# Three products of rounded halves in place of fp32 matmuls in two attention sums

**Trace summary.** One profiled execution on the slowest core, in us unless ns is written; L12 is line 12 of the kernel. 1 busy time (PEld: TensorE's weight loads), 2 busy tenths in 40 slices (PEclk: granted clock), 3 DMA queues, 4 the chain that ended last, 5 costly groups with the idle time before them and its releaser, 6 DMA issues.

```text
span 893.7 us, 17044 instructions
## 1 busy us (share of the span) xinstructions
PE 853.5 (96%) x6333; PEld 800.6 (90%) x6333; DVE 693.2 (78%) x1827; ACT 506.3 (57%) x1138; POOL 366.3 (41%) x377
## 2 busy tenths in 40 slices
PE   8889999999999999999999999999999999999864
PEld 8888999999999999999999999999999999999753
DVE  5838788797878879787887978787897878778523
ACT  3444756657475665746566574657557465754522
POOL 1633345444434544443454444245443434542211
PEclk9999999999999999999999999999999999999977
DMA  6010111011111101111110111111001110000000
GB/s 218 25 48 25 48 48 46 3 48 49 48 48 48 48 4 46 48 50 48 48 49 15 35 48 48 49 48 48 26 25 48 49 48 25 1 24 2 0 24 23
DMA packets 26816, 36.34 MB, mean 41 GB/s; under 512 B 864, under 2 KB 18160, under 8 KB 26736
## 3 DMA queue, kind: packets, MB, share of 16 engines
q1 hardware_dynamic: 26736, 35.27, 12.1%
HBM read 26.88 MB, written 8.39 MB: 39 GB/s over the span
## 4 chain that ended last, share of the span: by engine, by line
PE 80%; DVE 14%; issue 2%; ACT 2%; POOL 1%; DMA 0%; POOLq 0%; DVEq 0%
PE sums L1067 42%; PE proj L1033 27%; DVE prob L733 6%; PE rows L1050 4%; DVE hn L913 3%; DVE z L749 2%; PE turn L1086 2%; PE turn L1019 2%; PE turn L1122 2%; PE rows L1042 1%; DVE elu L760 1%; ACT xl L404 1%; DVE rz L747 1%; DMA x_in<-in_x 0%; DVE halves L669 0%
## 5 line engine op out<-in xcount | busy, mean ns | idle before, releaser
L1067 PE MATMUL sums<-y,prob 128*128 128x129 f32 x2048 | 258.0, 278 | 5.7 <-DVE prob L733 4.0
L1067 PEld LDWEIGHTS sums<-y,prob 128*128 128x128 f32 x2048 | 242.3, 192 | 14.9 <-DVE prob L733 7.7
L1067 PE MATMUL sums<-xl,prob 128*128 128x256 f32 (+1 forms) x1024 | 234.4, 382 | 6.7 <-DVE prob L778 5.0
L733 DVE SCALAR_TENSOR_TENSOR prob<-rows,r,mask 128x512 f32<-128x512 f32 x320 | 223.6, 743 | 2.4 <-PE rows L1050 2.3
L1067 PEld LDWEIGHTS sums<-xl,prob 128*128 128x128 f32 x1024 | 190.1, 191 | 35.0 <-issue 5.6
L1033 PE MATMUL proj<-w,hT 128*128 128x264 f32 (+2 forms) x1152 | 157.8, 293 | 3.7 <-POOL hT L346 3.0
L1033 PEld LDWEIGHTS proj<-w,hT 128*128 128x128 f32 x1152 | 147.2, 194 | 6.3 <-POOL hT L346 3.4
L346 POOL TENSOR_TENSOR hT<-whole,hT 128x512 fp32r<-128x512 f32 x62 | 78.1, 1281 | 167.9 <-ACT hT L419 167.9
L404 ACT COPY xl<-proj 128x258 f32<-128x258 f32 (+2 forms) x256 | 95.2, 372 | 65.0 <-PE proj L1033 62.2
L355 POOL TENSOR_TENSOR y<-xl,y 128x512 f32<-128x512 f32 x64 | 71.4, 1146 | 139.2 <-ACT y L432 139.2
L346 POOL TENSOR_TENSOR h2T<-whole,h2T 128x512 fp32r<-128x512 f32 x64 | 82.2, 1284 | 79.4 <-ACT h2T L419 79.3
(11 more groups left out here) (99 smaller groups left out, 1027.9 us busy)
## 6 DMA issues: line engine op xcount, KB each, us to landing
adj_in<-in_adj SPq DMA_DIRECT2D x16, 1024.0 KB, 5.1
x_in<-in_x SPq DMA_DIRECT2D x16, 512.0 KB, 3.8
out_x<-o SPq DMA_DIRECT2D x16, 512.0 KB, 2.8
prob<-in_L_gnn_W SPq DMA_DIRECT2D x1, 512.0 KB, 4.9
xl<-in_L_gnn_W SPq DMA_DIRECT2D x1, 512.0 KB, 7.4
xl<-in_L_gnn_W SPq DMA_DIRECT2D x1, 256.0 KB, 7.6
bias<-in_L_gnn_b SPq DMA_DIRECT2D x1, 256.0 KB, 7.5
bias<-in_L_gnn_b SPq DMA_DIRECT2D x1, 128.0 KB, 7.3
```

The costliest lines, as they stand in the source:

```text
L733: nc.vector.scalar_tensor_tensor(out=into[:, c, :], in0=rows_b[k][:], scalar=sc.r[:, c, i:i + 1], in1=mask[b.slot][:, c, :], op0=ALU.max, ...
L1067: last = nc.tensor.matmul(sums_b[k][:, j * n:(j + 1) * n], weight[:, c, d * P:(d + 1) * P], y(c), start=(c == 0), stop=(c == NC - 1))
```

**Old kernel.**

- median of 3 runs: 897.23 us (896.41 to 898.72)
- profiled execution, its time / its span: 895.54 us / 893.7 us
- granted TensorE clock, mean: 0.981
- PE busy: 853.5 us (96%)
- DVE busy: 693.2 us (78%)
- ACT busy: 506.3 us (57%)
- POOL busy: 366.3 us (41%)
- chain that ended last: PE 80%, DVE 14%, issue 2%, ACT 2%, POOL 1%

**Computes.**

```python
h = relu(layernorm(x))
# layer 1: 4 heads of 128 features; layer 2: 1 head of 256 features
xl = (h @ W).reshape(B, N, H, F)
e = leaky_relu(asrc[:, :, None, :] + adst[:, None, :, :], 0.2)
attn = softmax(where(mask[..., None], e, -1e9), axis=1)
out = einsum('bsdh,bshf->bdhf', attn, xl) + bias        # elu after layer 1
x = x + layer2(elu(layer1(h)))
# layer 3
h = relu(layernorm(x))
Wh = h @ W
e = leaky((Wh @ a1)[:, :, None] + (Wh @ a2)[:, None, :], 0.2)
attention = softmax(where(adj > 0, e, -9e15), axis=1)
x = x + leaky(einsum('bij,bjf->bif', attention, Wh), 0.2)
```

**Patch.** The fp32 matmuls of `sum2` and `sum3` become three fp32r products: ACT rounds the attention weights (`hi2`, `hi3`) and the scaled features (`scale2`, `scale3`), POOL makes the remainder of the weights (`lesser2`, `lesser3`), and DVE that of the features. The weights of layers 2 and 3 now share one buffer. The sums of layer 2 are made in pairs, product by product, over the two banks. The leaky output of layer 3 is one ACT instruction (`leaky_out`) in place of one on ACT and one on DVE (`leaky_sums`). DVE makes the moments of the `after` graph at the beginning of the step instead of in the middle. Instructions of ACT, DVE, POOL and PE around these are put in another order, and the elu is written in place.

```diff
+            def lesser3(s, c):
+                pool.wait_ge(hi3_made, s.tail.n * NC + (c + 1))
+                nc.gpsimd.tensor_tensor(prob3_lo[:, c, :], prob3[:, c, :], prob3_hi[:, c, :].bitcast(F32), ALU.subtract
+                                        ).then_inc(lo3_made, 1)
+
+            def lesser2(s, c):
+                pool.wait_ge(hi2_made, s.back.n * NC + (c + 1))
+                if s.tail:
+                    pool.wait_ge(sums_full, SUMS.use(s, "sum3", 1)[0] + 1)
+                nc.gpsimd.tensor_tensor(prob2_lo[:, c, :], prob2[:, c, :], prob2_hi[:, c, :].bitcast(F32), ALU.subtract
+                                        ).then_inc(lo2_made, 1)
+
...
-                if s.t == 0:
+                if s.after:
                     rstd(s.after, 0, norm1)
+                if s.tail:
+                    for c in range(NC):
+                        lesser3(s, c)
                 if s.front:
                     pool.wait_ge(r_made[0], s.front.n + 1)
-                    for h in range(HEADS):
-                        nc.gpsimd.tensor_tensor(
-                            y1[:, :, h, 0:HEAD_DIM], xl1[:, :, h * HEAD_DIM:(h + 1) * HEAD_DIM],
-                            y1[:, :, h, HEAD_DIM:HEAD_DIM + 1].to_broadcast([P, NC, HEAD_DIM]), ALU.mult
-                        ).then_inc(y1_made, 1)
+                    features1(range(HEADS) if s.t == 0 else range(1))
                 if s.t == 0:
                     split_w2_w3()
-                if s.after and s.t != 0:
-                    rstd(s.after, 0, norm1)
-                if s.tail:
-                    if s.tail.n > 0:
-                        pool.wait_ge(out_stored, s.tail.n * 16)
+                if s.back:
+                    for c in range(NC):
+                        lesser2(s, c)
+                if s.front and s.back:
+                    features1(range(1, HEADS))
+                if s.tail:
                     for a in range(2):
...
-                        nc.gpsimd.tensor_tensor(o[:, at, :], small[:, at, :], xb[s.tail.slot][:, at, :], ALU.add
+                        nc.gpsimd.tensor_tensor(o[:, at, :], o[:, at, :], xb[s.tail.slot][:, at, :], ALU.add
                                                 ).then_inc(out_made, 1)
                 if s.front:
                     if s.tail:
...
-            def low_sums(s, a):
+            def leaky_out(s, a):
 
                 use, b = SUMS.use(s, "sum3", a)
+                if a == 0:
+                    act.wait_ge(sums_free, use)
+                    if s.tail.n > 0:
+                        act.wait_ge(out_stored, s.tail.n * 16)
                 act.wait_ge(sums_full, use + 1)
-                nc.scalar.activation(small[:, 2 * a:2 * a + 2, :], sums_b[b][:].rearrange("p (c f) -> p c f", c=2),
-                                     ACT.Copy, scale=SLOPE).then_inc(small_made, 1)
+                nc.scalar.activation(o[:, 2 * a:2 * a + 2, :], sums_b[b][:].rearrange("p (c f) -> p c f", c=2),
+                                     ACT.Prelu, bias=0.0, alpha=SLOPE).then_inc(sums_free, 1)
...
-                nc.scalar.activation(xl3[:, c, 0:DIM], xl3[:, c, 0:DIM], ACT.Copy, scale=rz3[:, c:c + 1]).then_inc(y3_made, 1)
+                nc.scalar.activation(y3_hi[:, c, :], xl3[:, c, 0:DIM], ACT.Copy, scale=rz3[:, c:c + 1]).then_inc(y3_made, 1)
+
+            def hi3(s, c):
+                act.wait_ge(prob_full[2], s.tail.n * NC + (c + 1))
+                nc.scalar.copy(prob3_hi[:, c, :], prob3[:, c, :]).then_inc(hi3_made, 1)
+
+            def scale2(c):
+                nc.scalar.activation(y2_hi[:, c, :], xl2[:, c, :], ACT.Copy, scale=low2[:, c, :]).then_inc(y2_made, 1)
+
+            def hi2(s, c):
+                act.wait_ge(prob_full[1], s.back.n * NC + (c + 1))
+                if s.tail:
+                    act.wait_ge(sum3_hi_read, s.tail.n + 1)
+                nc.scalar.copy(prob2_hi[:, c, :], prob2[:, c, :]).then_inc(hi2_made, 1)
...
-                if s.back:
-                    from_proj(s, "proj2", 0, xl2[:, 0, :])
+                    exps3(s, 3)
+                if s.back:
+                    from_proj(s, "proj2", 0, xl2[:, 0, 0:DIM + 2])
+                if s.tail:
+                    hi3(s, 0)
+                    hi3(s, 1)
+                    hi3(s, 2)
                 if s.front:
                     score_exps(s.front, 0, sc1, y1[:, :, :, HEAD_DIM])
-                if s.tail:
-                    exps3(s, 3)
+                if s.back:
+                    from_proj(s, "proj2", 1, xl2[:, 1, 0:DIM + 2])
+                if s.tail:
                     scale3(s, 0)
-                if s.back:
-                    from_proj(s, "proj2", 1, xl2[:, 1, :])
-                if s.tail:
                     scale3(s, 1)
+                    hi3(s, 3)
+                if s.back:
+                    from_proj(s, "proj2", 2, xl2[:, 2, 0:DIM + 2])
+                if s.tail:
                     scale3(s, 2)
-                if s.back:
-                    from_proj(s, "proj2", 2, xl2[:, 2, :])
-                if s.tail:
                     scale3(s, 3)
                 if s.back:
-                    from_proj(s, "proj2", 3, xl2[:, 3, :])
+                    from_proj(s, "proj2", 3, xl2[:, 3, 0:DIM + 2])
...
-                if s.tail:
-                    low_sums(s, 0)
-                if s.back:
-                    score_exps(s.back, 1, sc2, xl2[:, :, DIM:DIM + 1])
-                if s.tail:
-                    low_sums(s, 1)
-                if s.back:
+                if s.back:
+                    score_exps(s.back, 1, sc2, low2[:])
                     act.wait_ge(r_made[1], s.back.n + 1)
+                    scale2(0)
+                    scale2(1)
+                if s.tail:
+                    leaky_out(s, 0)
+                    leaky_out(s, 1)
+                if s.back:
+                    scale2(2)
+                    scale2(3)
                     for c in range(NC):
-                        nc.scalar.activation(xl2[:, c, 0:DIM], xl2[:, c, 0:DIM], ACT.Copy,
-                                             scale=xl2[:, c, DIM:DIM + 1]).then_inc(y2_made, 1)
-                if s.front:
-                    elu_exp(0, SUMS.use(s, "head0", 1)[0])
+                        hi2(s, c)
                 if s.after and s.t != 0:
                     normalise(s.after, 0, norm1, x_in[s.after.slot], range(NC) if s.front else range(NC // 2, NC))
+                if s.front:
+                    elu_exp(0, SUMS.use(s, "head0", 1)[0])
...
             def layer_out(s, c):
 
                 use, k = SUMS.use(s, "sum2", c)
                 dve.wait_ge(sums_full, use + 1)
-                settle(nc.vector.reciprocal(rz2[:, c:c + 1], sums_b[k][:, DIM:DIM + 1]))
+                settle(nc.vector.reciprocal(rz2[:, c:c + 1], sums_b[k][:, DIM + 2:DIM + 3]))
                 if c == 0:
                     dve.wait_ge(xb_made, s.back.n + 1)
                 x1 = xb[s.back.slot][:, c, :]
                 nc.vector.scalar_tensor_tensor(out=x1, in0=sums_b[k][:, 0:DIM], scalar=rz2[:, c:c + 1],
                                                in1=x1, op0=ALU.mult, op1=ALU.add).then_inc(sums_free, 1)
+
+            def lesser2(s, c):
+                if s.tail:
+                    dve.wait_ge(sum3_hi_read, s.tail.n + 1)
+                dve.wait_ge(y2_made, s.back.n * NC + (c + 1))
+                nc.vector.scalar_tensor_tensor(out=y2_lo[:, c, :], in0=xl2[:, c, :], scalar=low2[:, c, :],
+                                               in1=y2_hi[:, c, :].bitcast(F32), op0=ALU.mult, op1=ALU.subtract
+                                               ).then_inc(y2_lo_made, 1)
...
-            def leaky_sums(s, a):
-                use, k = SUMS.use(s, "sum3", a)
-                dve.wait_ge(small_made, s.tail.n * 2 + (a + 1))
-                nc.vector.tensor_tensor(small[:, 2 * a:2 * a + 2, :], small[:, 2 * a:2 * a + 2, :],
-                                        sums_b[k][:].rearrange("p (c f) -> p c f", c=2), ALU.max
-                                        ).then_inc(sums_free, 1)
+            def lesser3(s, c):
+                dve.wait_ge(y3_made, s.tail.n * NC + (c + 1))
+                nc.vector.scalar_tensor_tensor(out=y3_lo[:, c, :], in0=xl3[:, c, 0:DIM], scalar=rz3[:, c:c + 1],
+                                               in1=y3_hi[:, c, :].bitcast(F32), op0=ALU.mult, op1=ALU.subtract
+                                               ).then_inc(y3_lo_made, 1)
...
+                if s.tail:
+                    settle(nc.vector.tensor_scalar(keep[:], count[s.tail.slot][:], 1.0, None, ALU.min))
+                    settle(nc.vector.tensor_scalar(empty[:], keep[:], -1.0, 1.0, ALU.mult, ALU.add))
+                if s.after:
                     moments1(s)
                     moments(0, norm1)
+                if s.t == 0:
                     first_norm(s.after)
                 if s.tail:
```

(181 more changed lines are left out.)

15 lines of the change are left out of this document (3 added, 12 removed).

**Estimate beforehand.** TensorE was taken as the bound (96% busy, 80% of the chain), DVE as full from layer 2's sums on. Per step -1.9 + 1 + 2 + 1, partly overlapping, gave +1.5 us, over 15 steps about 23: 920 us, range 880 to 945.

**Outcome.** The edit cost 9.7% of the run time.

The kernel became slower: 984.84 us median of 4 runs (981.72 to 989.94) against 897.98 us, a ratio of 1.0975 with a 95% interval of 1.0925 to 1.1025. That is 87 us; a full step in the middle takes 57.43 us on average in place of 51.95.

What follows compares the result with a forecast made beforehand.

Steps and rivals of the forecast that it cites:

- Three new waits: Against TensorE's gain, per step: ACT's rounding about 1 us, the bank wait about 2, layer 2's lower halves on DVE about 1.
- GpSimd's remainders of the attention weights: On GpSimd: the remainders were said to fit into its idle time, with no term in the sum.
- The lower halves of layer 2's features: On DVE, where it is full: about 1 us added; two leaky passes saved, but mostly where DVE waited anyway.
- ACT's rounding copies: Ahead of layer 3's sums: four weight chunks at 0.62 us, ACT idling only 1.45 us; about 1 us stays before TensorE.
- The wait of about 2 us between the pairs of layer 2's sums: DVE makes two head 1 weight chunks (1.40 us) between read-outs, the second some 0.6 us; TensorE stands about 2 us.
- TensorE's gain: Layers 2 and 3: three fp32r matmuls take 0.390 us against 0.448 for one fp32; 1.9 us a step gained.
- the moments at the front: At the beginning of the step: the moments fill an idle stretch and cost nothing.

**Why the prediction was wrong.**

The way was right, the size was not: slower by about 23 us was forecast (920 us, at most 945), and the kernel took 984.84 us, 87 us more than before. Three new waits were in its sum; the hold-up that made most of the loss was not.

**The main cause is that the new GpSimd (POOL) work holds DVE up.** The prediction disposed of it in one clause, that GpSimd's remainders of the attention weights fit into its idle time, and this is the step that failed. They do fit into GpSimd's own time (its share rose from 41% to 56%). But DVE instructions that read two tensors from SBUF, and some that read one, end only after the GpSimd instruction that was running when they began. The four instructions that make the lower halves of layer 2's features (`y_lo`) took 1.07 us each on average, and each of the 44 in the middle of the run ended 0.28 to 0.29 us after GpSimd's. With GpSimd's remainders beside them cut to 4 of 512 columns and its next work held back they took 0.48 us, and the kernel fell from 985 to 942.5 us. With the sums of layer 2 made one after another besides, it took 933.9 us, and with the same cut for layer 3 on top of that 906.7 us. So 42 and 27 of the 87 us came back when GpSimd was kept quiet beside these instructions, with what that gave back on TensorE's clock, and 9 with TensorE's order. The Trainium skill states this behaviour in SBUF — State Buffer, section "Who interferes with whom": a DVE instruction with two SBUF inputs contends with a GpSimd instruction that reads SBUF; the ports that they share are an exclusive lock, and the order of issue decides which of the two blocks. The trace agrees: the instruction with two SBUF inputs took 1.07 us beside GpSimd's and 0.48 us without.

**The lower halves of layer 2's features were put at about 1 us of DVE a step.** Alone, the four take 4 x 0.48 = 1.9 us; beside GpSimd they took 4.3. This size was guessed, though the kernel before had instructions that showed the risk. In the middle of its run its elu, with two inputs in SBUF, took 0.68 us 36 times and 1.06 to 1.33 us the 12 times that GpSimd was running beside it; and a `tensor_scalar` over 4 columns took 1.25 us beside a GpSimd instruction, and the next one, of the same shape, 0.17 us.

**ACT's rounding copies were to leave about 1 us in front of layer 3's sums.** That stretch did grow by 1.1 us, but not for this: with all of ACT's copies in place, and GpSimd's remainders of both layers cut to 4 columns and its next work held back, it was back at 7.64 us, against 7.75 before the change. What had grown was `reach`, a small DVE instruction ahead of head 0's scores, from 0.18 to 1.22 us, with GpSimd's remainders of layer 3 beside it. A right number had a wrong reason.

**The wait of about 2 us between the pairs of layer 2's sums was there, at 1.5 us** (0.30 and 1.18 us before the matmuls of the second pair, in the changed kernel as with GpSimd's remainders of layer 2 cut), yet removing it was worth little: with the four sums made one after another and nothing else changed the kernel took 977.6 us, 7 less. The wait for the late lower halves then fell on the first sum, and part of what the sums gained went to the next stretch, which grew from 14.89 to 15.81 us. With GpSimd's remainders of layer 2 cut it was worth 9 us, about 5 of them the clock's.

**The clock was not in the sum.** After the waits in layer 2's sums, in which TensorE was busy for 4.42 of 7.74 us, the granted clock fell to 0.57, between the levels of 2.4 and 1.2 GHz but mostly at the lower, for the second pair of sums. Between 300 and 800 us this cost 11.9 us, about 1.4 us a step. With the waits gone (GpSimd's remainders of layer 2 cut and the sums in turn) the same products ran at 1.00 throughout that stretch.

**TensorE's gain, put at 1.9 us a step, is real but mostly unspent.** Twelve fp32r matmuls of layer 2 advanced in 1.45 us where four fp32 ones took 1.74, which would be 2.3 us if all eight sums of a step gained as much. The prediction took the durations of two runs of matmuls, 5.38 and 3.12 us; by how far these runs advance, 5.21 and 2.96 us, the same sum gives 2.1. But with GpSimd's remainders of both layers cut and the sums in turn, the part of the step from the transposes of the mask to those that follow layer 2's sums, with the sums of layers 2 and 3 in it, took 25.78 us against 26.60 before the change, 0.8 less, and 1.1 us were given back right after it, where head 1 begins only when DVE has read out the third sum of layer 2. In that kernel the elu ahead of this read-out took 1.19 us beside a GpSimd instruction in place of 0.68, the same hold-up again; what the 0.5 us cost in time was not measured. That the moments at the front cost nothing held: the stretch with them takes 10.41 to 10.43 us in every kernel. The last 10 us (906.7 against 896.2) stay open: a full step takes 52.21 us on average against 51.95, some 4 us over 15 steps, and the rest lies outside them.

**What to carry to other kernels.**

Work moved to an idle GpSimd is not free for DVE: before pricing it, list what DVE runs at the same time, and let every instruction with two SBUF inputs, and small ones too, end no sooner than the GpSimd instruction that it meets. A DVE instruction of a few columns that takes over a microsecond in a trace is the sign to look for, and an instruction that reads one side from PSUM is the one to compare with. On a path where TensorE waits in one stretch, price the next stretch also at the lower clock level.

**What the runs showed of the hardware that was not expected.**

A DVE instruction waits for GpSimd's even when it is tiny: `reach`, 16 columns, took 1.220 us beside a GpSimd instruction of 1.3 us and 0.174 us without it. An instruction with one operand in PSUM did not wait: `prob` (an attention weight chunk), 512 columns, took 0.74 us in both kernels, also where GpSimd was running.

The wait is not confined to instructions with two SBUF inputs: `reach` reads one tensor from SBUF. The same section of the Trainium skill's page SBUF — State Buffer says that the `tensor_scalar` form, where its operands meet certain conditions, can also take the port that is shared with GpSimd, which agrees with the 1.220 us.

The clock fell within a step. In the changed kernel it stood at 1.00 from 404.44 to 424.20, fell to 0.57 for 3.95 us after a stretch in which PE was busy for 57% of the time, and was 1.00 again from 428.15 on. With GpSimd's remainders of layer 2 cut and the sums still in pairs it fell in 3 steps between 300 and 800 us instead of 7, and with the sums in turn besides it did not fall.
